# Decoder block on eight cores: another order of gate, own tokens and turned probabilities in the expert stage

**Profiler page.** How to read it: one execution, slowest core, us unless ns; L and a number is a source line. 1 busy time by engine, 2 the same in 40 slices (tenths; PEclk the granted TensorE clock), 3 DMA queues, 4 the chain that set the end, 5 groups by cost and what they waited for, 6 DMA issues and landing times.

```text
span 122.3 us, 3851 instructions; the slowest of 8 cores (120.0 to 122.3 us)
## 1 busy us (share of the span) xinstructions
PE 114.5 (94%) x1515; PEld 88.3 (72%) x1515; DVE 73.8 (60%) x233; ACT 62.2 (51%) x138; POOL 38.2 (31%) x77
## 2 busy tenths in 40 slices
PE   5999899899989999999999999999999997599992
PEld 4787688658657766567666777757888977488991
DVE  5752743567849889978879114281147628482961
ACT  0427726535438668689756666825452224711310
POOL 6950173312641926630420743000002391000000
PEclk9999999999999999999999999999999999859999
DMA  1627331565269750655410000000000000000000
GB/s 34 137 83 155 100 88 39 98 188 160 89 170 256 240 155 27 142 204 176 110 63 5 5 0 5 0 5 0 0 8 3 0 0 0 5 0 0 0 0 21
DMA packets 5829, 8.48 MB, mean 69 GB/s; under 512 B 1183, under 2 KB 3727, under 8 KB 5807
## 3 DMA queue, kind: packets, MB, share of 16 engines
q0 software_dynamic: 1360, 4.48, 12.4%
q1 hardware_dynamic: 4002, 3.41, 11.0%
q10 hardware_dynamic: 450, 0.35, 1.4%
HBM read 7.58 MB, written 0.66 MB: 67 GB/s over the span
## 4 chain that ended last, share of the span: by engine, by line
PE 88%; DVE 5%; issue 4%; ACT 1%
PE bank L983 16%; PE bank L1176 7%; PE bank L1347 6%; PE bank L987 6%; PE bank L1158 6%; PE bank L1339 5%; PE bank L1247 4%; PE bank L1263 3%; PE bank L1135 3%; PE bank L1225 3%; PE bank L1049 3%; PE bank L1099 3%; PE bank L1081 2%; PE bank L1148 2%; PE bank L1138 2%
## 5 line engine op out<-in xcount | busy, mean ns | idle before, releaser
L983 PE MATMUL bank<-idle 128*128 128x256 bf16 x152 | 25.7, 300 | 1.3 <-DVE idle L767 1.3
L816 DVE TENSOR_REDUCE nmax<-bank 128x1 f32<-128x384 f32 (+1 forms) x32 | 19.2, 619 | 5.3 <-PE bank L1140 5.1
L983 PEld LDWEIGHTS bank<-idle 128*128 128x128 bf16 x152 | 15.3, 109 | 5.8 <-issue 1.4
L656 ACT ACTIVATE prob<-bank 128x512 f32<-128x512 f32 x28 | 16.3, 597 | 4.7 <-PE bank L1158 4.5
L551 POOL TENSOR_TENSOR rstd<-veps,neghalf 128x2 f32<-128x2 f32 (+1 forms) x8 | 5.5, 689 | 24.0 <-DVE veps L760 23.9
L801 DVE TENSOR_REDUCE nmax<-bank 128x4 f32<-128x1024 f32 (+1 forms) x8 | 7.3, 953 | 7.9 <-PE bank L1057 7.9
L546 POOL TENSOR_SCALAR_AFFINE_SELECT prob<-prob 128x512 f32<-128x512 f32 x8 | 5.1, 639 | 18.6 <-ACT prob L656 18.6
L694 ACT ACTIVATE prob<-bank 77x512 f32<-77x512 f32 x16 | 8.7, 594 | 4.0 <-PE bank L1251 4.0
L1158 PE MATMUL bank<-Qs,Ks 77*128 77x128 bf16 x112 | 10.4, 219 | 0.0
L1339 PE MATMUL bank<-xownT,mw_sb 128*128 128x128 f32 x64 | 9.3, 298 | 0.2 <-issue 0.2
L1176 PE MATMUL bank<-prob,Vs 128*32 128x128 f32 x224 | 9.3, 279 | 0.0
(11 more groups left out here) (169 smaller groups left out, 230.3 us busy)
## 6 DMA issues: line engine op xcount, KB each, us to landing
mw_sb<-in_mw POOLq DMA_DIRECT2D x8, 512.0 KB, 5.3
Ks<-k_scr SPq DMA_DIRECT2D x8, 144.0 KB
Qs<-q_scr SPq DMA_DIRECT2D x4, 144.0 KB
late_sb<-in_late SPq DMA_DIRECT2D x1, 390.0 KB, 4.9
k_scr<-kparts SPq DMA_DIRECT2D x6, 64.0 KB, 2.0
x_sb<-in_x SPq DMA_DIRECT2D x2, 128.0 KB, 3.4
before_sb<-in_before POOLq DMA_DIRECT2D x1, 256.0 KB, 4.0
q_scr<-qparts SPq DMA_DIRECT2D x3, 64.0 KB, 3.0
```

The costliest lines, as they stand in the source:

```text
L656: act.activation(prob[n % PRB][:, i * S:(i + 1) * S], ps[k][:], ACT.Exp).then_inc(s_exp, 1)
L816: dve.tensor_reduce(nmax[n - NG][:, i:i + 1], ps[k][:, 0:key_blocks(n) * P], AX.X, ALU.max, negate=True)\
L983: pe.matmul(bank[:, 0:W], idle[:, 0:P], idle[:, 0:W], start=True, stop=True)
```

**Timings so far.**

| what | value |
|---|---|
| time, median of 3 runs | 124.23 us (124.16 to 124.66) |
| span of the profiled execution, slowest core | 122.3 us |
| spans of the 8 cores | 120.0 to 122.3 us |
| TensorE busy, core 0 | 114.5 us (94%) |
| VectorE busy | 73.8 us (60%) |
| ScalarE busy | 62.2 us (51%) |
| share of the chain that ended last | PE 88%, DVE 5%, issue 4%, ACT 1% |
| granted clock, core 0, 102 to 106 us | 1.00, TensorE busy 1.98 of 4.00 us |
| granted clock, core 0, 106 to 110 us | 0.57, TensorE busy 4.00 of 4.00 us |
| granted clock, core 0, 107 to 109 us | 0.50 |

**Task.**

```python
x = x + attention(layernorm(x))            # causal, ALiBi, 16 heads
x = x + cross_attention_mlp(layernorm(x), ctx)
# the last stage, on layernorm(x); E = 8 experts, T = 512, cap = 128
scores = einsum('BTC,CE->BTE', x, gate_w)
probs = softmax(scores, axis=-1)
top_p, top_idx = top_k(transpose(probs, (0, 2, 1)), cap)
xin = take_along_axis(x, top_idx)
h = gelu(einsum('BElC,ECH->BElH', xin, w1))
y = einsum('BElH,EHC->BElC', h, w2) * top_p
out = scatter_add(y, top_idx)              # plus the residual x
```

**Patch.** Own tokens are picked right after the last tile is turned, ahead of the last gate block. The exponentials of gate blocks 0 and 1 stand each behind its maximum, ahead of the copy of the last turned tile; the last normalisation stands ahead of the second gate maximum. Seven fill matmuls of the two groups behind the last turn become one. The expert steps of TensorE move into the table: the probabilities are turned behind the out unit of expert 0, the first rank matmuls behind that of expert 1, and the second rank matmuls ahead of that of expert 3.

```diff
--- before.py
+++ after.py
@@ -138,8 +138,9 @@
 con 2 6, cex 3 1 0, mt 1 6, fill 2 3, fill 2 3, my 0 5, cex 3 2 7, cex 3 3 4, cv 3 1 7, ms 0 5, mc 1 6, cv 3 3 7,
 mh 1 0 6, coc 3 7, mh 1 1 4, fill 3 3, p3 0, mr 1 0 6, cot 3 5, mr1 1 1 4, fill 3 7, con 3 5, my 1 4, mx_ 0, mt 2 5,
 fill 5 7, mc 2 5, ms 1 4, mh 2 0 5, mh 2 1 6, mr 2 0 5, x3t 0 7, fill 5 3, p3 1, mr1 2 1 6, x3c 0 7, my 2 6, mx_ 1,
-gg 0 7, fill 2 4, fill 2 4, ms 2 6, x3t 1 5, ow 0 4, x3c 1 5, gg 1 5, gz 0 7, p3 2, ow 1 4, fill 7 6, gz 1 5, mx_ 2,
-gp 0, x3t 2 5, fill 5 7, x3c 2 5, gg 2 5, ow 2 4, fill 2 7, xoc 4, gz 2 5, gx 0, gx 1, gp 1, gx 2, gp 2
+gg 0 7, fill 2 4, fill 2 4, ms 2 6, x3t 1 5, ow 0 4, x3c 1 5, gg 1 5, gz 0 7, p3 2, gx 0, ow 1 4, fill 7 6, mx_ 2,
+gz 1 5, gx 1, x3t 2 5, ow 2 4, gp 0, x3c 2 5, fill 1 6, gg 2 5, xoc 4, gz 2 5, gx 2, gp 1, gp 2,
+eh 0, eh 1, eh 2, eo 0, pt, eo 1, rs 0, eh 3, eo 2, eh 4, rs 1, eo 3, eh 5, eo 4, eh 6, eo 5, eh 7, eo 6, eo 7
 """
 ORDER = [(what, *map(int, args)) for what, *args in
          (step.split() for line in ORDER_TABLE.split("\n") for step in line.split(",") if step.strip())]
@@ -1319,14 +1320,13 @@
                                     stop=True)
                 ins.then_inc(s_gate, 1)
 
-            play({"mx0": first_max, "nt0": first_negmax, "sc0": first_scores, "pv0": first_values, "xt": turn_xn, "kz1": first_keys, "kproj": part_keys, "krest": key_rest, "qproj": queries, "qrest": query_rest, "vproj": values_in, "ctx": context,
-                  "max": max_scores, "nmt": negmax, "sc": scores, "pv": values, "ot": output, "ont": turn_on,
-                  "res": residual, "x2t": turn_xn2, "q2": cross_queries, "cmx": cross_max, "cnt": cross_negmax,
-                  "csc": cross_scores, "cv": cross_values, "cot": cross_output, "mt": turn_con, "mh": hidden_mlp,
-                  "my": mlp, "x3t": turn_xn3, "ow": own_xn, "gg": gate, "fill": fill})
+
 
             def rank_spread(n):
 
+                if n == 0:
+                    pe.wait_ge(s_prT, 1)
+                    pe.wait_ge(s_rankpicks, 16 * NG)
                 for i, k in enumerate(rank_banks):
                     at = slice(VW * i, VW * i + PARTS * E)
                     ins = pe.matmul(take(k, s_rank, NG * n + i + 1)[:], picks_sb[at, n], prT[at], start=True, stop=True,
@@ -1334,6 +1334,9 @@
                 ins.then_inc(s_rankp, 1)
 
             def expert_hidden(e):
+                if e == 0:
+                    pe.wait_ge(s_moew, 16 * WEIGHT_PIECES)
+                    pe.wait_ge(s_xownT, 1)
                 bank = take(hid_banks[e % HIDDEN], s_gelu, e + 1)
                 for c in range(NC):
                     ins = pe.matmul(bank[:, c * P:(c + 1) * P], mw1_sb[:, e, c * P:(c + 1) * P], xownT[:],
@@ -1348,25 +1351,19 @@
                                     start=(c == 0), stop=(c == NC - 1), skip_group_check=True)
                 ins.then_inc(s_y, 1)
 
-            pe.wait_ge(s_moew, 16 * WEIGHT_PIECES)
-            pe.wait_ge(s_xownT, 1)
-            for e in range(HIDDEN):
-                expert_hidden(e)
-            pe.wait_ge(s_prparts, len(G_BLOCKS))
-            prT_to = take(prT_bank, s_prT, 1)[:].bitcast(BF16)
-            for t in range(NT):
-                ins = pe.transpose(prT_to[:, t * P:(t + 1) * P], prparts[:, t].rearrange("p i w -> p (i w)"), identb[:])
-            ins.then_inc(s_prTp, 1)
-            for e in range(E):
-                expert_out(e)
-                if e == 0:
-                    pe.wait_ge(s_prT, 1)
-                    pe.wait_ge(s_rankpicks, 16 * NG)
-                    rank_spread(0)
-                if e == 2:
-                    rank_spread(1)
-                if e + HIDDEN < E:
-                    expert_hidden(e + HIDDEN)
+            def turn_probs():
+                pe.wait_ge(s_prparts, len(G_BLOCKS))
+                prT_to = take(prT_bank, s_prT, 1)[:].bitcast(BF16)
+                for t in range(NT):
+                    ins = pe.transpose(prT_to[:, t * P:(t + 1) * P], prparts[:, t].rearrange("p i w -> p (i w)"), identb[:])
+                ins.then_inc(s_prTp, 1)
+
+            play({"mx0": first_max, "nt0": first_negmax, "sc0": first_scores, "pv0": first_values, "xt": turn_xn, "kz1": first_keys, "kproj": part_keys, "krest": key_rest, "qproj": queries, "qrest": query_rest, "vproj": values_in, "ctx": context,
+                  "max": max_scores, "nmt": negmax, "sc": scores, "pv": values, "ot": output, "ont": turn_on,
+                  "res": residual, "x2t": turn_xn2, "q2": cross_queries, "cmx": cross_max, "cnt": cross_negmax,
+                  "csc": cross_scores, "cv": cross_values, "cot": cross_output, "mt": turn_con, "mh": hidden_mlp,
+                  "my": mlp, "x3t": turn_xn3, "ow": own_xn, "gg": gate, "fill": fill,
+                  "eh": expert_hidden, "eo": expert_out, "pt": turn_probs, "rs": rank_spread})
 
 
 # ---- launch: the host only lays data out, and adds constants that depend on shapes and on the core ----
```

**Effect.** The kernel now needs 2.6% less time.

| what | before | after |
|---|---|---|
| time, median | 124.24 us (124.16 to 124.66) | 121.09 us (120.91 to 121.19) |
| ratio, with 95% interval | | 0.9743 (0.9720 to 0.9767) |
| span of the profiled execution, slowest core | 122.3 us | 119.4 us (core 3) |
| spans of the 8 cores | 120.0 to 122.3 us | 118.2 to 119.4 us |
| mean granted clock | 0.986 on seven cores, 1.000 on core 1 | 0.999 to 1.000 on all |

The kernel is faster by 2.6%, 3.15 us. These are the spans and clocks of the cores after; core 1's line answers to the earlier trace rows.

The account below looks back on a forecast made before the run. The prediction held that TensorE bounds the last stage only where it is fed. Order 1.9 + 0.9 - 0.6 = 2.2 us plus a clock dip of about 1.4 us, taken as 3.4 or so, gave 121.0 us (120.2 to 122.5).

Parts of the forecast that it names:

- The chain of the gate: Last stage, gate: last maximum, table load and last probabilities come 2.0 us earlier, first rank matmuls about 1.9 us.
- order term: TensorE, last stage: rank matmuls 1.9 us earlier, 0.9 us expert product before them, 0.6 us stalls back; 2.2 us gained.
- The clock: TensorE after the hole: the shrunken hole lets the clock hold, saving about 1.4 us of stretched matmuls.
- The new expert order as a gain: TensorE's expert steps: 0.92 us product ahead of the first rank matmuls, less stalls of 0.2 and 0.4 us.
- The own tokens first: Own tokens' copy no longer waits behind fills and gate: about 0.8 us earlier, first experts from 99.5 to 102.4.
- The way to the other side: TensorE: fewer fills and new short stalls drop the clock earlier and longer, 3.7 us stretched instead of 1.4; 124.4 us.

**Why the prediction was right, and where a term was not.**

The forecast was 121.0 us (120.2 to 122.5) and the time is 121.09 us, down from 124.24.

The last stage is counted here on each core from the copy of the turned third tile, its entry, to the issue of the output's DMA. "The turn" is TensorE's turning of the probabilities; the rank matmuls spread them, and VectorE's comparisons read the result from PSUM banks, bank 6 among them, which a later out unit needs.

The main cause is the place of two small exponentials of the gate on ScalarE. Before, they stood behind the copy of the own tokens, and VectorE waited 2.11 us for them. It could not do the first block's probabilities, nor behind them the last gate maximum; ScalarE's table load for GELU waited for that maximum, and the turned probabilities came last, so that TensorE stood still for 2.0 us. Moved alone, on the kernel before, the two exponentials gave 121.09 us (ratio 0.9751, against 0.9743 for the whole change), and the last stage took 20.16 to 20.19 us on every core, where it had taken 21.94 us with the clock held and about 23.5 us with the clock fallen.

**The chain of the gate: right up to the table load.** The forecast was that the last maximum, the table load and the last probabilities come 2.0 us earlier and the first rank matmuls about 1.9. From the core that the forecast had read to the slowest core after, counted from the entry, the last maximum moved from 5.22 to 3.17 us and the table load from 5.84 to 3.80. The last probabilities were ready 1.8 us earlier (6.58 us after the entry instead of 8.38), and the rank matmuls moved from 9.99 to 8.09 us, of which the order made only 1.6, as the order term below shows. The Trainium skill, "ScalarE: Activation LUTs", section "What ACT_TABLE_LOAD costs", gives 1,283 ns for the load and 1,380 ns of drain beside it. The load agrees (1.28 us), but here ScalarE's next activation starts 0.01 us behind it and its last one ended 0.02 us ahead of it, so this switch cost 1.3 us; the measurement decides.

**The clock: right, a little more than forecast.** Seven of eight cores of before fell to 0.50, which is 1.2 GHz, for some time after the hole; the forecast priced this at 1.4 us and expected the clock to hold. It held on all cores. The cost was about 1.6 us: 23.5 us for the last stage on cores that fell, 21.94 on the one that did not. With 16 idle matmuls put in the hole of the kernel before, all eight cores took 21.94 us and the time fell to 0.9868 of before (0.9808 to 0.9929), about 1.6 us, so half of the gain can be had with no work moved. The Trainium skill, "TensorE: Matmul & The Clock Gate", section "HAM oscillation — how this bites in real kernels", describes matmul bursts between waits that each start at the lower clock. The trace agrees in part: the lower clock came behind the wait of 2.0 us, but on core 0 the burst started at a granted clock of 1.00 and fell about 1 us into it (0.59 from 106 to 107 us), and on core 1 it did not fall at all.

**The order term, "1.9 + 0.9 - 0.6 = 2.2 us": mis-sized, it measured 1.68 us.** Its parts are rank matmuls that come 1.9 us earlier, an out unit of 0.9 us moved ahead of them, and 0.6 us given back as new stalls. Two errors went the same way. The 1.9 us was read on a core whose clock had already fallen ahead of the rank matmuls; on the undisturbed core they came at 9.69 us, so the order moved them by 1.60 us and 0.3 us of the 1.9 belonged to the clock, whose cost the forecast then added as a term of its own. And the stalls given back were 0.8 us, not 0.6. From the rank matmuls to the end the undisturbed core of before took 12.25 us and the changed kernel 12.17, so the unit of 0.9 us put ahead of them left 0.08 us. Of the stalls, that at the second rank matmuls was 0.15 us more than before (0.2 forecast). That for bank 6 was 0.6 us (0.4 forecast): the weight loads of the unit ahead of it and of the one that needed the bank started 1.51 us apart, where unhindered units start 0.89 us apart.

**The new expert order as a gain: wrong.** The forecast counted a net 0.3 us for it. With that order alone undone, the last stage took 20.17 us instead of 20.26: the new order costs 0.09 us. An out unit ahead of the turn fills a hole of about 1.1 us, but it must wait for its GELU, until 5.83 us after the entry, and holds up the turn: the probabilities were ready at 6.58 us, and the turn began at 6.83 us, against 6.64 with the order of before. That delays the rank matmuls by 0.17 us. And only two units then stand between the second rank matmuls and the unit that needs one of their banks, so that the unit moved ahead of the rank matmuls gives back only the 0.08 us above.

**The own tokens first: right (0.8 us earlier forecast, 0.9 measured), but worth little.** Put late again, together with the fills that the change took out, they cost 0.31 us with the new expert order. With the expert order of before their place made no difference (20.17 us with them first, 20.18 with them late), for the turn waits for the probabilities in both, and started 6.64 to 6.66 us after the entry. Without the early exponentials, own tokens and new expert order brought 0.05 us together, and the clock still fell on four or five cores in three of four executions.

**The way to the other side**, fewer fills and new short stalls that let the clock fall, did not happen: granted clock 0.999 to 1.000 after.

The total was nearer than its terms, which is in part luck: the order was 0.5 us too large, the clock 0.2 too small, and the forecast had written its sum of 3.6 us (2.2 and 1.4) as 3.4 or so and taken 3.2 of it.

**What to carry to other kernels.**

A small step on an engine that is mostly idle can hold a long chain if it stands behind a copy that comes late; look for the first instruction of the late chain and for what stands ahead of it on its engine, before reordering the busy engine. Price a hole in TensorE's work twice, for the wait itself and for the clock behind it, and read the first on a core whose clock did not fall. Compare stages from the same event on each core: here this repeated within 0.03 us, while the slowest core's time varied by some tenths with the core's entry.

**What the runs showed of the hardware.**

- With the same hole of 2.0 us, the clock fell on seven cores of one execution of the kernel before and held on the eighth; in ten other executions it fell on two to seven cores. A few are enough, since the slowest core sets the time: the execution with two such cores still took 124.37 us. Why one core falls and another does not stays open.
- With a wait of 1.92 us ahead of the first out unit (exponentials late, the rest as changed) the clock fell on four or five cores in three executions and on none in the fourth, which took 122.31 us.
- On the cores of before whose clock fell, the stage took 23.48 to 23.59 us, although the first rank matmuls came anywhere from 9.69 to 10.78 us after its entry. The loss was nearly the same wherever in the work the lower clock fell.
- With a hole of 1.08 us ahead of the turn (expert order of before, exponentials early) the clock held on all eight cores, at 0.998 or more in every execution.
- Idle matmuls on zeros held the clock as well as real ones: 1.91 us of them in the hole, and 0.998 or more on all cores.
